# Moving GpSimd's indirect transfers to the head of its step, and the turn and output projection later in TensorE's, in a two-layer gated cross-attention kernel

## The chip, the cores and the metric

The kernel runs on the 8 cores of one Trainium2 chip (cores 0 to 3 on one die, 4 to 7 on the other). Every core gets the same program and the whole input, rolled so that its own four tiles of 128 tokens come first. The metric is the device time of the slowest core in microseconds.

## What is computed

The input has 32 sequences of 128 tokens, 128 wide, and a context of 77 rows of width 64 for each. Two layers of gated cross attention follow, each with a feed-forward part:

```python
x = x + tanh(g_xattn[0]) * xattn0(layernorm(x), ctx)   # 16 heads of 8, softmax over 77 keys
x = x + tanh(g_ffn[0]) * moe(layernorm(x))             # 8 experts, top 2, relu, 128 -> 512 -> 128
x = x + tanh(g_xattn[1]) * xattn1(layernorm(x), ctx)
x = x + tanh(g_ffn[1]) * peer(layernorm(x))            # product keys over 1024 experts, batch norm over all tokens
```

Attention, for one tile of 128 tokens:

```python
q = h @ Wq + bq;  k = ctx @ Wk + bk;  v = ctx @ Wv + bv
out = softmax(q @ k.T / sqrt(8)) @ v      # per head
y = concat(out) @ Wo + bo
```

## The kernel before

The program is written engine by engine, with semaphores by hand: the order of the code of an engine is the order of its instructions. Each attention layer is a loop of 32 steps, one for each tile; all engines have a function `step(tile)` of their own. In step t, TensorE makes the scores of tile t+1, transposes the probabilities of tile t (`probsT`, PT 0 to 2), multiplies them with the values of tile t (`values`, three parts), makes value rows of t+1 and keys and queries of t+2, and finishes tile t-1: it turns the normalised attention output (`turn_o`, L1009, reads On) and projects it (`output`, L1017, reads OTs). In layer 0 the router's work of earlier tiles is mixed in (`routing`, `turn`).

VectorE normalises the output of tile t-1 (`norm_sums` L1413 and `norm_outputs` L1420), takes the maxima of the scores of tile t+1 (`maximum`, L1385, one for each of two score banks), subtracts them (`shift`, L1396), and adds the projection of tile t-1 to X (`residual`, L1429). It also does layer statistics (L1538 and L1544 for the router, L1333 in layer 1). ScalarE copies results out of PSUM: `xk_evac` L723, `v_evac` L732, `pt_evac` L772, `ot_evac` L763, and does the exponentials (L750).

The PSUM bank B7 holds the values product of a tile, the turned output and the projection. So `values(tile, 0)` waits for `x_updated`, which `residual` of the tile before raises:

```python
pe.wait_ge(s["pt_evac"], g.t * NG + q + 1)
if q == 0:
    pe.wait_ge(s["v_evac"], g.t + 1)
    pe.wait_ge(s["v_rest"], g.t + 1)
    later(pe, s["x_updated"], g.t)
```

GpSimd's step makes the block-diagonal keys (`kbd`, L576), which wait for XK, then the rstd of tile t+3, and in layer 0 the output bias and the rstd for the router (`route_rstd`, L596 and L598, which wait for VectorE's L1544). At the end of its step in layer 0 it sends token numbers to their slots (`send`, L607, two indirect transfers for a tile, from step 8 on). In layer 1 it fetches two rows of expert output for each token of tile t+5 (`fetch`, L587, two indirect transfers), in the middle of its step, ahead of `centre` and `late_rstd` (L563, L553, L555), and in steps 8 to 23 it fills a part of an index table (`iota_part`, L568). Between the layers runs the mixture of experts, 71 blocks; after layer 1 the product-key part.

SyncE's own transfers (context rows, weights, rows of x) are issued by waits of their own and the change leaves them as they are.

Of the kernel before, what the change touches and what calls it, by code (L numbers as in the profile page):

```python
# [33 lines left out]
NG = 3  # L34
# [99 lines left out]
def build(nc, dram, out):  # L134

    with ExitStack() as ctx:
# [370 lines left out]
        def _(pool):  # L507
# [113 lines left out]
            for l in range(LAYERS):  # L621
# [24 lines left out]

                def step(tile):

                    if has(tile + 2):
                        kbd(tile + 2, l)  # L650
                    if has(tile + 3):
                        ln_rstd(tile + 3, l)
                    if l == 0:
                        add_output_bias(tile.t)
                        if tile.t >= 1:
                            route_rstd(tile.t - 1)
                        for t in sends_at(tile.t):
                            send(t)
                    if l == 1:
                        if tile.t + NF - 1 < TILES:  # L660
                            fetch(tile.t + NF - 1)
                        if tile.t >= CENTRE_LAG:
                            centre(tile.t - CENTRE_LAG)
                        if tile.t >= 1:
                            late_rstd(tile.t - 1)
                        if IOTA_AT <= tile.t < IOTA_AT + IOTA_PARTS:
                            iota_part(tile.t - IOTA_AT)
                attn_tiles(step)
                if l == 0:
                    route_rstd(TILES - 1)  # L670
                    for at in range(TILES, TILES + SEND_LAG + 1):
# [35 lines left out]
        def _(act):  # L707
# [8 lines left out]
            for l in range(LAYERS):  # L716
# [73 lines left out]
                def step(tile):  # L790
# [10 lines left out]
                    if not first(tile):  # L801
                        ot_evac(tile + -1)
# [4 lines left out]
                    pt_evac(tile, 1)  # L807
                    pt_evac(tile, 2)
# [111 lines left out]
        def _(pe):  # L920
            pe.wait_ge(s["consts_set"], 1)
            pe.wait_ge(s["first_loaded"], 16 * N_FIRST)
            for l in range(LAYERS):
# [163 lines left out]
                def step(tile):  # L1087
# [5 lines left out]
                    if not first(tile):  # L1093
                        turn_o(tile + -1)
# [6 lines left out]
                    probsT(tile, 1)  # L1101
                    probsT(tile, 2)
                    if not first(tile):
                        output(tile + -1)
# [8 lines left out]
                    if has(tile + 1):  # L1113
                        scores(tile + 1, 2)
                        scores(tile + 1, 3)
# [192 lines left out]
        def _(dve):  # L1308
# [66 lines left out]
            for l in range(LAYERS):  # L1375
# [73 lines left out]
                def step(tile):  # L1449
# [43 lines left out]
                    if l == 0:  # L1493
# [4 lines left out]
                        for c in groups_at(at, RANK_LAG):  # L1498
                            read_ranks(c)
                    if not first(tile):  # L1500
# [3 lines left out]
                    if l == 0 and at >= 3:  # L1504
                        largest(at - 3)
                    if has(tile + 1):
                        shift(tile + 1, 0)
                        maximum(tile + 1, 1)
# [570 lines left out]
```

## Time and profile before

| | us |
|---|---|
| time, median of 3 runs | 766.38 (764.83 to 768.62) |
| span of the profiled execution, slowest core (core 3) | 766.5 |
| spans of cores 0 to 3 | 756.6, 763.9, 757.8, 766.5 |
| spans of cores 4 to 7 | 729.3, 728.8, 724.8, 726.6 |
| TensorE busy on core 3 | 640.9 (84%) |
| VectorE busy | 560.0 (73%) |
| ScalarE busy | 440.2 (57%) |
| GpSimd busy | 412.4 (54%) |

A time is that of the slowest core. The span is the time between the first and the last instruction of a core in one profiled execution; here it stands 0.1 us from the median of the runs. The busy shares are means over stages that differ. The two attention layers on core 3 run from about 27 to 243 us and from about 442 to 654 us; the experts lie between them.

### The profile page before, as it was taken

What the parts mean: (1) busy time and instruction counts of PE and PEld (TensorE: products, weight loads), DVE (VectorE), ACT (ScalarE), POOL (GpSimd) and SP (SyncE); (2) the same over time, 40 slices, a digit from 0 to 9 for tenths busy, and PEclk for the clock granted to TensorE, in tenths of its full rate; (3) what the DMA queues carried; (4) which work ended last, traced back from release to release, by engine and by line L of the source; (5) the groups of instructions that cost most, each with busy time, mean ns of one, the idle gap of its engine ahead of it and who ended that gap; (6) DMA issues with size and microseconds to landing.
All of it is one profiled execution on the core that took longest, in us unless ns stands there. A gap on an engine that the chain in (4) does not pass through costs nothing.

```text
span 766.5 us, 20605 instructions; the slowest of 8 cores (724.8 to 766.5 us)
## 1 busy us (share of the span) xinstructions
PE 640.9 (84%) x6344; PEld 556.3 (73%) x6344; DVE 560.0 (73%) x2056; ACT 440.2 (57%) x1131; POOL 412.4 (54%) x666
## 2 busy tenths in 40 slices
PE   4999999999985069999995788999899999945757
PEld 3888887877774069999995677777777777623747
DVE  3789788888874456666664678888788888469993
ACT  2888877777762024444442577777777777212343
POOL 5344766676665555555552656677777653400603
PEclk9999999999995579999999799999999999956575
DMA  3222232310000012222242111222110100000000
GB/s 86 54 60 65 58 81 56 67 46 16 21 16 8 17 46 70 71 71 72 68 71 45 48 55 58 70 69 56 29 30 27 31 23 6 1 0 1 0 1 15
DMA packets 38397, 32.31 MB, mean 42 GB/s; under 512 B 8992, under 2 KB 32291, under 8 KB 38291
## 3 DMA queue, kind: packets, MB, share of 16 engines
q1 hardware_dynamic: 30928, 21.33, 10.7%
q0 software_dynamic: 6368, 8.89, 5.0%
q8 instruction: 55, 0.90, 0.5%
q10 hardware_dynamic: 995, 0.77, 0.4%
q14 instruction: 51, 0.42, 0.2%
HBM read 23.79 MB, written 7.18 MB: 40 GB/s over the span
## 4 chain that ended last, share of the span: by engine, by line
PE 55%; DVE 25%; issue 9%; another core or an unknown queue 4%; ACT 3%; POOL 1%; DVEq 1%; DMA 1%; SPq 0%; ACTq 0%; POOLq 0%
PE S L1149 9%; PE B L1160 8%; PE S L962 8%; DVE E L1396 5%; PE B L1017 4%; PE PT L979 4%; PE B L1001 4%; PE B L942 2%; PE B L1009 2%; DVE mx L1385 2%; DVE xn L1327 2%; PE B L943 2%; DVE On L1420 2%; PE B L933 2%
## 5 line engine op out<-in xcount | busy, mean ns | idle before, releaser
L962 PE MATMUL S<-Kbd,G 128*128 128x308 f32 x512 | 163.8, 444 | 2.2 <-ACT G L742 1.0
L742 ACT ACTIVATE G<-B,bq 32x128 f32<-32x128 f32 x256 | 91.9, 359 | 54.0 <-PE B L952 47.5
L617 POOL DMA_INDIRECT Xg<-x_rows,order x71 | 72.6, 1022 | 67.1 <-PE PT L1138 56.3
L1396 DVE TENSOR_TENSOR E<-S,mx 128x512 f32<-128x512 f32 (+1 forms) x256 | 108.4, 465 | 0.2
L1385 DVE TENSOR_REDUCE mx<-S 128x8 f32<-128x616 f32 x128 | 100.1, 782 | 9.7 <-PE S L962 7.4
L962 PEld LDWEIGHTS S<-Kbd,G 128*128 128x128 f32 x512 | 89.5, 194 | 23.7 <-issue 4.8
L772 ACT ACTIVATE PTs<-PT 128x512 f32<-128x512 f32 (+1 forms) x192 | 95.2, 522 | 18.2 <-PE PT L979 10.2
L750 ACT ACTIVATE E<-E 128x616 f32<-128x616 f32 x128 | 91.8, 717 | 6.8 <-DVE E L1396 2.6
L1001 PE MATMUL B<-Vbd,PTs 128*64 128x18 f32 x2048 | 81.7, 211 | 4.8 <-issue 3.0
L576 POOL TENSOR_TENSOR Kbd<-XK,hmask 128x308 f32<-128x308 f32 x64 | 45.1, 704 | 75.0 <-ACT XK L723 74.6
L1001 PEld LDWEIGHTS B<-Vbd,PTs 128*64 128x64 f32 x2048 | 72.9, 139 | 13.9 <-issue 7.8
L979 PE MATMUL PT<-ident,E 128*128 128x128 f32 x512 | 77.9, 275 | 1.5 <-ACT PTs L772 1.0
L587 POOL DMA_INDIRECT YG<-y_rows,slot_i x64 | 63.2, 988 | 28.5 <-issue 14.4
L1149 PE MATMUL S<-XT,w_now 128*128 128x128 f32 x568 | 76.9, 279 | 0.2
L1160 PE MATMUL B<-w,HT 128*128 x568 | 75.3, 276 | 1.4 <-DVE HT L1748 1.3
L979 PEld LDWEIGHTS PT<-ident,E 128*128 128x128 f32 x512 | 61.8, 142 | 14.8 <-ACT PTs L772 2.5
L607 POOL DMA_INDIRECT id_rows<-ids,row_u x64 | 63.9, 999 | 15.2 <-issue 15.2
L1149 PEld LDWEIGHTS S<-XT,w_now 128*128 128x128 f32 x568 | 70.7, 196 | 0.8 <-issue 0.8
L1160 PEld LDWEIGHTS B<-w,HT 128*128 128x128 f32 x568 | 69.2, 192 | 1.8 <-issue 1.8
L1748 DVE TENSOR_SCALAR HT<-S,b1T 128x128 f32<-128x128 f32 x142 | 43.3, 346 | 30.4 <-PE S L1149 18.7
L835 ACT ACTIVATE HT<-S,b1T 128x128 f32<-128x128 f32 x142 | 44.6, 364 | 33.3 <-issue 25.4
L827 ACT ACTIVATE XT<-PT 128x128 f32<-128x128 f32 x71 | 19.7, 278 | 60.7 <-PE PT L1138 60.3
(231 smaller groups left out, 1297.1 us busy)
## 6 DMA issues: line engine op xcount, KB each, us to landing
y_rows<-ysb SPq DMA_DIRECT2D x71, 64.0 KB
w<-in_w SPq DMA_DIRECT2D x16, 256.0 KB
ctxT<-in_ctxT SPq DMA_DIRECT2D x64, 58.0 KB
X<-in_x SPq DMA_DIRECT2D x8, 256.0 KB, 3.5
x_rows<-shared SPq DMA_DIRECT2D x32, 64.0 KB
Xg<-x_rows,order POOLq DMA_INDIRECT x71
id_rows<-ids,row_u POOLq DMA_INDIRECT x64
YG<-y_rows,slot_i POOLq DMA_INDIRECT x64
```

The costliest lines, as they stand in the source:

```text
L607: nc.gpsimd.indirect_dma_start(out=id_rows, out_offset=bass.IndirectOffsetOnAxis(ap=row_u[:, c, t:t + 1], axis=0), in_=ids[:, t:t + 1], in ...
L617: nc.gpsimd.indirect_dma_start(out=Xg[b % NX][:], out_offset=None, in_=x_rows, in_offset=bass.IndirectOffsetOnAxis(ap=order[:, b:b + 1], a ...
L742: cp = nc.scalar.activation(QZ[tile.par][rows, q, :], B6[rows, 0:P], ACT.Identity, bias=bq[l][rows, 0:1])
L750: nc.scalar.activation(e, e, ACT.Exp, scale=SCALE).then_inc(s["e_ready"], 1)
L772: nc.scalar.activation(PTs[q][0:rows, 0:blocks, :], PTB[b][0:rows, 0:blocks * P].rearrange("p (h n) -> p h n", h=blocks), ACT.Copy).then_i ...
L962: mm = nc.tensor.matmul(SB[b][:, q % 2, 0:QH * LK], QZ[tile.par][:, q, :], Kbd[tile.par][:].rearrange("p h k -> p (h k)"), start=True, sto ...
L979: tr = nc.tensor.transpose(bank[:, P * j:P * j + P], e[:, q // 2, P * j:P * j + P], ident[:])
L1001: mm = nc.tensor.matmul(B7[m:m + TOKM, cols], pT[:, j, m:m + TOKM], Vmain[tile.par][:, cols], start=(q == 0 and j == 0), stop=(q == 2 and ...
L1149: mm = nc.tensor.matmul([S0, S1][f // 2][:, b % 2, P * (f % 2):P * (f % 2) + P], w1_now[b % 2][:, P * f:P * f + P], XT[b % 2][:], start=Tr ...
L1160: mm = nc.tensor.matmul([B6, B7][b % 2][:, 0:D], HT[b % 2][:, f, :], w2[:].rearrange("p e f d -> p (e f d)")[:, bass.ds(e * DFF + f * D, D ...
L1385: nc.vector.tensor_reduce(m.rearrange("p (q h) -> p q h", q=2), sc, AX.X, ALU.max).then_inc(s["smax_ready"], 1)
L1396: sub = nc.vector.tensor_tensor(e, sc[:, :, :, k0:k1], mq[:, :, :, None].to_broadcast([P, 2, QH, k1 - k0]), ALU.subtract)
```

## The change

Three engines get another order, and GpSimd a new wait.

GpSimd: in layer 0 the sends that stood at the end of step t-1 stand at the head of step t; in layer 1 the fetch moves from the middle of the step to its head. Both are held until TensorE has finished the second of the three values products of tile t-1 (`pv_done`). TensorE: `turn_o` moves from behind PT 0 to behind PT 1, `output` from behind PT 2 to between the third and the fourth scores. ScalarE: `ot_evac` moves from behind PT 0 to behind PT 1. VectorE: `residual` moves from ahead of the first shift to behind the second maximum.

```diff
+                def after_values(tile):
+
+                    later(pool, s["pv_done"], (tile + l * TILES).t * NG - 1)
+
                 def step(tile):
 
+                    if l == 0:
+                        for n, t in enumerate(sends_at(tile.t - 1)):
+                            if n == 0:
+                                after_values(tile)
+                            send(t)
+                    elif tile.t + NF - 1 < TILES:
+                        after_values(tile)
+                        fetch(tile.t + NF - 1)
                     if has(tile + 2):
                         kbd(tile + 2, l)
...
-                        for t in sends_at(tile.t):
-                            send(t)
                     if l == 1:
-                        if tile.t + NF - 1 < TILES:
-                            fetch(tile.t + NF - 1)
...
-                    for at in range(TILES, TILES + SEND_LAG + 1):
+                    for at in range(TILES - 1, TILES + SEND_LAG + 1):
...
                     pt_evac(tile, 0)
-                    if not first(tile):
-                        ot_evac(tile + -1)
...
                     pt_evac(tile, 1)
+                    if not first(tile):
+                        ot_evac(tile + -1)
```

TensorE, a step of layer 0 before, from behind PT 0: the turn of On, the router's logits, value rows, keys (L931, L933), PT 1 and PT 2, the projection, third and fourth scores, the router's turn, queries; the values follow.

```order
L1009 MATMUL B<-ident,On 128x128
L1045 MATMUL B<-wr,shared 128x8
L942 MATMUL B<-wva,ctxT 128x128
L943 MATMUL B<-wva,ctxT 104x128
L931 MATMUL B<-ident,xn 128x128
L933 MATMUL B<-ctxT,wk 128x77
L976 MATMUL PT<-ident,E 104x128 x2
L979 MATMUL PT<-ident,E 128x128 x4
L1017 MATMUL B<-wo,OTs 128x128
L962 MATMUL S<-Kbd,G 128x308 x2
L1039 MATMUL B<-ident,shared 128x128
L952 MATMUL B<-XK,wq 128x128
```

The same stretch of TensorE's step in the changed program, whose lines are 8 further down (L1017 is now the turn, L1025 the projection).

```order
L1053 MATMUL B<-wr,shared 128x8
L950 MATMUL B<-wva,ctxT 128x128
L951 MATMUL B<-wva,ctxT 104x128
L939 MATMUL B<-ident,xn 128x128
L941 MATMUL B<-ctxT,wk 128x77
L984 MATMUL PT<-ident,E 104x128 x2
L1017 MATMUL B<-ident,On 128x128
L987 MATMUL PT<-ident,E 128x128 x4
L970 MATMUL S<-Kbd,G 128x308
L1025 MATMUL B<-wo,OTs 128x128
L970 MATMUL S<-Kbd,G 128x308
L1047 MATMUL B<-ident,shared 128x128
```

The turn stands behind PT 1, and the projection stands between the last two scores.

VectorE, the same place in layer 0 before: copy of the router's logits, residual (L1429), largest, first shift (L1396), second maximum (L1385), router statistics.

```order
L1405 TENSOR_TENSOR Vbd<-B,rmask 104x16x8
L1559 TENSOR_TENSOR lg<-B,br 128x8
L1429 TENSOR_TENSOR X<-B,X 128x128
L1564 MAX top<-lg 128x8
L1396 TENSOR_TENSOR E<-S,mx 128x512
L1396 TENSOR_TENSOR E<-S,mx 128x104
L1385 TENSOR_REDUCE mx<-S 128x8
L1538 BN_STATS st6r<-X 128x6
```

In the changed program, with L1438 as the residual.

```order
L1414 TENSOR_TENSOR Vbd<-B,rmask 104x16x8
L1569 TENSOR_TENSOR lg<-B,br 128x8
L1405 TENSOR_TENSOR E<-S,mx 128x512
L1405 TENSOR_TENSOR E<-S,mx 128x104
L1574 MAX top<-lg 128x8
L1394 TENSOR_REDUCE mx<-S 128x8
L1438 TENSOR_TENSOR X<-B,X 128x128
L1548 BN_STATS st6r<-X 128x6
```

The residual stands behind the second maximum, right ahead of the statistics that read its result.

GpSimd, a step of layer 1 with an iota before: the fetch (L587, two transfers) behind the rstd of tile t+3.

```order
L576 TENSOR_TENSOR Kbd<-XK,hmask 128x308
L536 TENSOR_TENSOR veps<-mv,lneps 128x1
L538 TENSOR_TENSOR rstd<-veps,mhalf 128x1
L587 DMA YG<-y_rows,slot_i 128x128 x2
L563 TENSOR_TENSOR XC<-xp,srow 128x128
L553 TENSOR_TENSOR vepsp<-mvp,lneps 128x1
L555 TENSOR_TENSOR rstdp<-vepsp,mhalf 128x1
L568 IOTA shared 128x512
```

In the changed program:

```order
L536 TENSOR_TENSOR veps<-mv,lneps 128x1
L538 TENSOR_TENSOR rstd<-veps,mhalf 128x1
L563 TENSOR_TENSOR XC<-xp,srow 128x128
L553 TENSOR_TENSOR vepsp<-mvp,lneps 128x1
L555 TENSOR_TENSOR rstdp<-vepsp,mhalf 128x1
L568 IOTA shared 128x512
L587 DMA YG<-y_rows,slot_i 128x128 x2
L576 TENSOR_TENSOR Kbd<-XK,hmask 128x308
```

The pair of transfers now stands behind everything else of the step before and ahead of the next step's Kbd.

## Rows read from the trace of the kernel before

**Rows 1.** Spans and mean granted TensorE clock of two cores.

```profile
core 3: 766.5 us, clock 0.913
...
core 5: 728.8 us, clock 0.909
```

**Rows 2.** Stretches of core 3: length, then busy time (instructions) of each engine.

```profile
core 3: us, PE busy (x) PEld busy (x) DVE busy (x) ACT busy (x) POOL busy (x), PEclk, DMA share, GB/s
...
77.50:217.60 140.10, 132.39 (x1488) 110.28 (x1485) 117.30 (x458) 109.61 (x282) 93.58 (x161) 1.00 0.21 48
441.60:625.00 183.40, 165.79 (x1870) 140.18 (x1871) 153.89 (x480) 137.05 (x338) 126.74 (x222) 1.00 0.16 46
56.62:62.90 6.28, 6.28 (x77) 5.48 (x73) 5.39 (x21) 5.35 (x15) 2.56 (x6) 1.00 0.20 49
630.13:636.15 6.02, 6.01 (x74) 5.22 (x70) 5.61 (x19) 5.26 (x14) 3.19 (x6) 1.00 0.05 13
```

**Rows 3.** The same view of core 5, its two attention layers.

```profile
27.10:225.40 198.30, 194.93 (x2268) 167.99 (x2266) 171.93 (x675) 161.05 (x421) 130.53 (x230) 0.98 0.21 52
422.10:616.40 194.30, 190.83 (x2207) 162.97 (x2204) 168.03 (x548) 155.29 (x390) 140.03 (x245) 1.00 0.16 45
```

**Rows 4.** Waits of core 3: engine, line, releaser: us in total, times, longest.

```profile
PE B L1009 <- DVE On L1420: 26.4, 40, 1.3
```

**Rows 5.** Timeline, core 3, clean step of layer 0: start, length, engine, line.

```profile
59.08 0.34 PE L933 MATMUL B<-ctxT,wk 65*128 65x77 f32 x2
59.09 0.27 ACT L763 ACTIVATE OTs<-B 128x128 f32<-128x128 f32 x1
...
59.70 0.45 ACT L732 ACTIVATE Vbd<-B 64x64 f32<-64x64 f32 x2
...
60.14 1.20 PE L962 MATMUL S<-Kbd,G 128*128 128x308 f32 x4
60.17 0.87 ACT L772 ACTIVATE PTs<-PT 104x256 f32<-104x256 f32 x2
...
61.18 0.27 PE L1039 MATMUL B<-ident,shared 128*128 128x128 f32 x1
...
61.49 0.79 DVE L1385 TENSOR_REDUCE mx<-S 128x8 f32<-128x616 f32 x1
...
61.61 0.65 PE L1001 MATMUL B<-Vbd,PTs 128*64 128x18 f32 x16
...
62.20 0.28 DVE L1538 BATCH_NORM_STATS2 st6r<-X 128x6 f32<-128x128 f32 x1
...
63.30 0.17 DVE L1544 BATCH_NORM_AGGREGATE mvr<-st6r 128x2 f32<-128x6 f32 x1
```

**Rows 6.** Timeline, core 3, a step of layer 0 with sends.

```profile
153.53 0.17 DVE L1544 BATCH_NORM_AGGREGATE mvr<-st6r 128x2 f32<-128x6 f32 x1
...
154.78 1.06 POOL L607 DMA_INDIRECT id_rows<-ids,row_u  x1 [0.17 <-issue]
...
155.43 0.34 PE L933 MATMUL B<-ctxT,wk 65*128 65x77 f32 x2
...
155.81 0.34 ACT L723 ACTIVATE XK<-B 128x205 f32<-128x205 f32 x1 [0.69 <-issue]
...
156.26 0.39 PE L1017 MATMUL B<-wo,OTs 128*128 128x128 f32 x2
...
157.80 0.29 DVE L1429 TENSOR_TENSOR X<-B,X 128x128 f32<-128x128 f32 x1 [0.55 <-PE B L1017]
...
158.28 0.65 PE L1001 MATMUL B<-Vbd,PTs 128*64 128x18 f32 x16
```

**Rows 7.** Timeline, core 5, a step of layer 0 with sends.

```profile
149.16 0.39 PE L1017 MATMUL B<-wo,OTs 128*128 128x128 f32 x2
...
150.06 0.27 DVE L1429 TENSOR_TENSOR X<-B,X 128x128 f32<-128x128 f32 x1
```

**Rows 8.** Timeline, core 3, a step of layer 1 with a fetch.

```profile
557.75 1.03 POOL L587 DMA_INDIRECT YG<-y_rows,slot_i  x1 [0.17 <-issue]
...
560.89 0.26 DVE L1413 RECIPROCAL rden<-B 128x16 f32<-128x16 f32 x1 [0.82 <-remote]
```

More of the change, by code:

```diff
@@ L1092, in step @@
                     probsT(tile, 0)
-                    if not first(tile):
-                        turn_o(tile + -1)
                     if l == 0:
@@ L1101, in step @@
                     probsT(tile, 1)
+                    if not first(tile):
+                        turn_o(tile + -1)
                     probsT(tile, 2)
-                    if not first(tile):
-                        output(tile + -1)
                     if l == 1 and (tile.t == SHIFT_AT or tile.t >= COV_LAG):
@@ L1114, in step @@
                         scores(tile + 1, 2)
+                    if not first(tile):
+                        output(tile + -1)
+                    if has(tile + 1):
                         scores(tile + 1, 3)
@@ L1499, in step @@
                             read_ranks(c)
+                    if has(tile + 1):
+                        shift(tile + 1, 0)
+                    if l == 0 and at >= 3:
+                        largest(at - 3)
+                    if has(tile + 1):
+                        maximum(tile + 1, 1)
                     if not first(tile):
@@ L1503, in step @@
                         residual(tile + -1)
[L1504 to L1508, printed above, removed]
                     if l == 1 and at == SHIFT_AT:
```

## Prediction

> **What bounds the kernel now.** I read the spans of the cores first. The metric is the slowest core, core 3, with 766.5 us, while core 5 runs the same program in 728.8 us [rows 1]. The granted clock is 0.91 on both, so the clock doesn't tell them apart. Second come the busy times by stretch. In both attention layers TensorE is the bound: a step of layer 0 without indirect transfers is 6.28 us long, all of it TensorE busy, and one of layer 1 is 6.02 us with 6.01 busy [rows 2]. While GpSimd's indirect transfers run, core 3 is slower: 20 steps of layer 0 take 140.1 us (7.00 each, 132.4 busy) and 26 steps of layer 1 take 183.4 us (7.05 each, 165.8 busy) [rows 2]. Core 5 takes 198.3 us for all 31 steps of layer 0 and 194.3 us for those of layer 1, 6.40 and 6.27 each [rows 3].
>
> Third come the waits: TensorE stands 26.4 us in front of the turn of the attention output (L1009), for On [rows 4]. The timeline says why. In layer 1 the pair of transfers starts at 557.75, the reciprocal that only needs the values product starts at 560.89, 3.14 us later, and On and its turn come behind it [rows 8]. In layer 0 the pair starts at 154.78; the output projection ends at 156.26+0.39 = 156.65, but the residual that waits for it starts at 157.80, 3.02 us after the pair's start [rows 6]. On core 5 the projection ends at 149.55 and its residual follows at 150.06 with no idle time [rows 7]. So on core 3's die what TensorE finishes after the pair starts is seen late, at about 3 us from the start. It is not all of it: the key product that ends at 155.43+0.34 = 155.77, 0.99 us from the start, has its copy XK running at 155.81 [rows 6]. I call this the **hold**: work of TensorE that ends between somewhere in 1.0 to 1.9 us (I take 1.4) and 3.0 us from a pair's start is seen at 3.0.
>
> **The change, part by part**, on the clean step of layer 0 that starts at 56.62 [rows 2, 5].
>
> (a) The turn leaves its place ahead of the value rows. That removes the wait for On: at most the 26.4 us of rows 4, and TensorE's own sum per step stays, since nothing is added.
>
> (b) The residual moves behind the second maximum on VectorE. The first values product of a tile may not start before the residual of the tile before it (it writes the same PSUM bank and waits for x_updated). So a chain closes that was not there: fourth scores, second maximum, residual, values. Scores end at 60.14+1.20 = 61.34; the maximum starts at 61.49 now and holds VectorE until 62.20, 0.71, before the next may start; the residual takes 0.29 (157.80 in rows 6); from its end at 158.09 to the values at 158.28 it is 0.19 [rows 6]. That is 61.34+0.02+0.71+0.29+0.19 = 62.55, where the values now start at 61.61 [rows 5]: TensorE stands **0.94 us in every step**, with transfers or without, on every core. In layer 1 the router's turn (L1039) between scores and query is missing, one pass of 128 columns. Four passes of 308 columns take 61.18-60.14 = 1.04, so this one takes about 0.11 (an estimate by columns), and the stall is about 1.05. This can't be hidden: the maximum needs the fourth scores, and behind them TensorE has only the query product.
>
> (c) ScalarE copies the turned output behind PT 1. From the key product's start (59.08) to the copies of V it is 0.62, to PT 1 0.47 more; the first of the two PT copies (0.87 together) gives way about 0.27 later, and the copy OTs takes 0.27: it ends 1.63 after the key product's start [rows 5]. TensorE reaches the projection's new place, between third and fourth scores, 60.14-59.08 = 1.06 after that start, less 0.22 for the projection (two passes), which is gone from there, plus 0.11 for the turn, which comes in, plus 0.52 for one of the two scores: 1.47. With 0.1 for the handoff TensorE waits about 0.2. A clean step then costs 6.28+0.94+0.2 = 7.4 us in layer 0, against 6.28, and about 6.02+1.05+0.2 = 7.3 in layer 1, against 6.02. In every fourth step of layer 1 the covariance product stands ahead of the third scores and covers the 0.2.
>
> (d) The transfers. The new wait is for the second values product, which ends about 0.5 us before the next step starts. But GpSimd comes to it late: ahead of it stand the two rstd instructions of the step before, which wait for VectorE's statistics at its step's end. In rows 6 the statistics start at 153.53 and the transfers at 154.78, 1.25 later. The statistics stand 63.30-61.49 = 1.81 behind the second maximum [rows 5], 2.0 with the residual between them; the next step starts 0.71+0.29+0.19 and the values' 62.90-61.61 = 1.29 behind it, 2.5. So the pair starts about 2.0+1.25-2.5 = 0.8 us into the next step, and later by an iota instruction in 16 steps of layer 1: no row here has its length, so between nothing and one transfer's 1.06 [rows 6]; I take the middle, 0.5, and 1.3 for the start. So the wait itself costs nothing; it is the place in the queue that decides. Kbd stands behind the pair now, but it waits for XK, which comes later still, and it is wanted a step later: nothing.
>
> With the hold (1.4 to 3.0 from the start) a pair at 0.8 catches what ends from 2.2 to 3.8 us into the step: the key product (59.08-56.62-0.11+0.34 = 2.7), PT 1 and the turn. They are seen at 3.8 instead of 2.7, and the whole ScalarE chain of (c), which has no slack, slides by 1.1. In iota steps (start 1.3, hold from 2.7) it is the turn (about 2.8) that is seen at 4.3; the copy then ends at 4.6 and not at 3.8, 0.8 later.
>
> **The sum on core 3**, against 766.5 us (the median of the runs is 766.38, the same within 0.1): 8 clean steps of layer 0 at +1.1: 9. 20 steps with sends from 7.00 to 7.4+1.1 = 8.5 in three of four and 7.4 in one, 8.2 on average: +24 (the excess of 7.00 over core 5's 6.40 is 0.6, that of layer 1's 7.05 over 6.27 is 0.8, so I take three of four sends as held). Layer 1: 16 iota steps from 7.05 to 7.3+0.7 = about 7.9: +13; 10 others from 7.05 to about 8.25: +12; the last five steps, without transfers, +1.2 each: +6. Together +64, and I take 1 off for the routing tail: **829 us**.
>
> **A rule weighed.** On core 3 the residual runs late behind a pair, on core 5 not [rows 6, 7]. The Trainium skill, SBUF — State Buffer, section "Who interferes with whom", says "DMA never contends with a compute engine", and that TensorE and ScalarE have ports of their own; core 5 agrees, core 3 does not. By it the hold would not be a matter of the transfers at all and terms with the hold would fall away; that is rival B.
>
> **Rivals.**
> B, no hold on the new places. The pair starts elsewhere, and what it delays may have slack. For it: core 5 shows none [rows 7], and in layer 0 the excess is already smaller than in layer 1. Against: 3.14 and 3.02 us in rows 8 and 6, in both layers, and the even 7.05 of 26 steps. Then only (b) and (c) count. Core 3: 9 + 20 x (7.4+0.1-7.00) = 10 + 26 x (7.4-7.05) = 9 + 6 = +34: 800 us. Core 5 is 728.8 + 31 x 1.1 + 31 x 1.2 less 5 for the On waits it has: 795. Lower bound with (c) at nothing: 800 - 11 = 788.
> C, the other side: faster. The removed wait for On and the hold are worth all of core 3's excess, and the chain of (b) is hidden. One mechanism: the residual is done before TensorE is through with turn and query, because VectorE gets wo_done and runs the maximum faster than I read. The excess is (766.5-728.8) = 38 us over 62 steps; so the stall of (b)+(c) would have to be under 0.6 us per step, where rows 5 give 0.94+0.2. If it were nothing: about 726 us.
> D, GpSimd reaches the wait in time and it binds. Then the pair starts about 0.2 us before the step, the hold ends 2.8 into it, and the first maximum, PT 0 and the key product are all seen there; PT 2 waits for the copy of PT 0 (2.8+0.6), which puts the step at about 7.9: +9, +18, +22, +6: 821 us. It would be the change doing what it says; the queue order speaks against it.
>
> **How the numbers follow.** A (hold on the new places) 0.53, 829 us; B 0.30, 800; D 0.06, 821; C 0.07, 726; within 0.5% of now (which about is what a measurement of this kernel can tell from no change) 0.04, if (b) is half of what I read and the hold is gone. Range: from B's lower bound 786 to A with every send held and 0.2 more per step, 844. C lies outside. Faster 0.07, same 0.04, slower 0.89.
>
> **What would show it.** TensorE's first values product (now L1001, the same product after) with idle time ahead of it, released by VectorE's X, about 0.9 us in every step: (b). No wait for On any more: (a). Idle time at the projection for OTs, 0.2 us in clean steps: (c), and 0.8 to 1.3 behind a pair on core 3 alone: the hold. Pairs starting 0.8 to 1.3 us after the step's first scores, idle time of GpSimd ahead of them being for the statistics and not for TensorE: (d). The two dies: under A they stay some 35 us apart, under B within 10. Wrong would be: steps at 6.3 us, or the values starting before the residual's wait matters.

## The result and the profile after

The changed kernel takes 808.17 us (median of 4 runs, 805.80 to 809.38), the kernel before 766.52 (4 runs): ratio 1.052, 95% interval 1.047 to 1.056. It is slower by 41.7 us. Some executions take some per cent longer because the clock of one die is lower in them; the ratios leave these out, and so do the two times given for split_changed, which had two such runs of four. Below, two cores of the profiled execution: span and granted TensorE clock.

```profile
core 3: 793.8 us, clock 0.920
...
core 7: 807.4 us, clock 0.921
```

Both dies take longer now than either did before: the medians are 791.0 us for cores 0 to 3 and 803.6 for cores 4 to 7, where they were 760.9 and 727.7. The slower die is the other one. Next, the stretches of core 7 in the form of rows 2: layer 0, layer 1, one clean step (one without indirect transfers) of layer 0 and one of layer 1.

```profile
28.70:268.34 239.64, 202.56 (x2257) 166.21 (x2255) 178.22 (x674) 164.10 (x419) 130.44 (x230) 0.98 0.16 43
468.40:694.60 226.20, 193.87 (x2198) 161.90 (x2196) 175.38 (x546) 156.25 (x388) 135.00 (x243) 1.00 0.14 38
57.20:64.73 7.53, 6.62 (x75) 5.43 (x74) 5.68 (x21) 5.46 (x14) 2.56 (x6) 1.00 0.29 88
674.81:682.12 7.31, 6.29 (x74) 5.14 (x71) 4.89 (x13) 5.18 (x14) 1.86 (x5) 1.00 0.00 0
```

The same two stretches of core 3 before the change, which the rows ahead of the prediction show only in part:

```profile
27.30:243.40 216.10, 201.03 (x2267) 168.69 (x2265) 173.97 (x676) 162.82 (x420) 130.54 (x230) 0.98 0.20 47
441.60:653.70 212.10, 193.08 (x2205) 163.39 (x2205) 176.78 (x549) 157.03 (x388) 136.98 (x245) 1.00 0.14 41
```

Layer 0 costs 239.64 - 216.10 = 23.5 us more, layer 1 226.20 - 212.10 = 14.1 more; the middle, the start and the end together make the other 3.3 of 807.4 - 766.5 = 40.9. TensorE's busy time over a whole layer is the same within 1.5 us in layer 0 and 0.8 in layer 1: the loss is idle time of TensorE, and the waits of core 7 name it. (PE is TensorE's matmuls, PEld its loads of weights, which run beside them.)

```profile
PE B L1009 <- DVE X L1438: 58.1, 61, 2.8
...
PEld B L1025 <- ACT OTs L771: 25.3, 38, 1.3
```

61 waits, 58.1 us: the first values product waits for the residual. Of the wait for On two places with 2.8 us together are left, at the ends of the two layers, where rows 4 had 40 with 26.4 us. The timeline of the clean step, which answers to rows 5:

```profile
59.59 0.27 ACT L771 ACTIVATE OTs<-B 128x128 f32<-128x128 f32 x1
...
59.91 0.49 PE L1025 MATMUL B<-wo,OTs 128*128 128x128 f32 x2
...
60.23 0.68 PE L970 MATMUL S<-Kbd,G 128*128 128x308 f32 x2
...
60.95 0.80 DVE L1394 TENSOR_REDUCE mx<-S 128x8 f32<-128x616 f32 x1 [0.43 <-PE S L970]
...
61.67 0.28 DVE L1438 TENSOR_TENSOR X<-B,X 128x128 f32<-128x128 f32 x1
...
62.10 0.65 PE L1009 MATMUL B<-Vbd,PTs 128*64 128x18 f32 x16 [0.85 <-DVE X L1438]
```

The chain reads downwards: fourth scores end at 60.91, second maximum from 60.95, residual from 61.67, values from 62.10. TensorE has had nothing to do since its query product (61.25). The step is 7.53 us (6.28 before), one of layer 1 is 7.31 (6.02 before), on core 3 and on core 7. On core 3 the steps with transfers are as long as those without. On both, every fourth step has more for TensorE to do (7.66 us in layer 0, 7.87 in layer 1, where the covariance product is in it). On core 7 some steps of layer 0 and its last three are longer still.

A step of core 7 in layer 0 with sends (first scores at 109.36) shows one way in which such an extra arises:

```profile
110.32 1.06 POOL L607 DMA_INDIRECT id_rows<-ids,row_u  x1 [0.18 <-issue]
...
111.64 0.95 POOL L607 DMA_INDIRECT id_rows<-ids,row_u  x1 [0.27 <-issue]
111.72 0.34 PE L941 MATMUL B<-ctxT,wk 65*128 65x77 f32 x2
...
111.89 0.39 PE L984 MATMUL PT<-ident,E 128*104 128x128 f32 x2
...
112.09 0.34 ACT L731 ACTIVATE XK<-B 128x205 f32<-128x205 f32 x1 [0.36 <-issue]
...
113.24 0.38 ACT L780 ACTIVATE PTs<-PT 104x256 f32<-104x256 f32 x1 [0.46 <-PE PT L987]
...
113.84 0.49 PE L1025 MATMUL B<-wo,OTs 128*128 128x128 f32 x2 [0.49 <-ACT OTs L771]
```

The pair starts 0.96 us into the step, where 0.8 was forecast. The key product ends at 112.06, 1.74 us behind the pair's start, and is seen at once (XK at 112.09). PT 1 ends at 112.28 (1.96) and its copy starts at 113.24 (2.92), though the copies of V were through at 112.78: 0.46 us lost. That is the hold, and its price here: the step is 7.96 us, 0.43 over a clean one, and the stall for the residual behind it is still 0.85.

More often it is the key product. In five steps, each the one of four with more to do, the pair starts later, at 1.17, and the key product ends 1.65 us behind it. Here is the first of them (first scores at 101.18):

```profile
102.35 1.06 POOL L607 DMA_INDIRECT id_rows<-ids,row_u  x1 [0.18 <-issue]
...
103.66 0.34 PE L941 MATMUL B<-ctxT,wk 65*128 65x77 f32 x2
...
104.50 0.34 ACT L731 ACTIVATE XK<-B 128x205 f32<-128x205 f32 x1 [0.94 <-PE B L941]
```

It ends at 104.00 and is copied from 104.50, 0.50 late and 2.15 us behind the pair's start. Of the 20 steps with sends seven lose 0.4 to 0.6 us (five by the key product, one by PT 1, one by the turn), three lose 0.2, and ten lose nothing, although their pairs start at much the same places, 0.96 to 1.24 us into the step.

In layer 1 the hold is there in some steps and costs nothing (core 7, an iota step):

```profile
623.88 1.03 POOL L587 DMA_INDIRECT YG<-y_rows,slot_i  x1 [0.17 <-PE S L970]
...
625.17 0.60 PE L987 MATMUL PT<-ident,E 128*128 128x128 f32 x4
...
627.19 0.60 ACT L780 ACTIVATE PTs<-PT 128x512 f32<-128x512 f32 x1 [0.90 <-PE PT L987]
...
628.54 0.65 PE L1009 MATMUL B<-Vbd,PTs 128*64 128x18 f32 x16 [0.96 <-DVE X L1438]
```

PT 2 ends at 625.77 and is copied from 627.19, at least 0.90 late (in five of the 26 steps with fetches it is late by 0.6 to 1.1). But the values behind it wait for X until 628.54 in any case: the new stall lies over the hold.

### The profile page after: what moved, and what is told of

The parts are those of the page before. It is cut to its first block, busy times and chain, and to the rows that moved or that the text cites. A ratio compares the mean times of both kernels' runs of the same rounds, so it can differ in the third digit from the quotient of the medians.

```text
span 807.4 us, 20654 instructions; the slowest of 8 cores (790.6 to 807.4 us)
## 1 busy us (share of the span) xinstructions
PE 644.8 (80%) x6344; PEld 553.9 (69%) x6344; DVE 564.9 (70%) x2056; ACT 441.5 (55%) x1131; POOL 412.2 (51%) x666
## 4 chain that ended last, share of the span: by engine, by line
PE 68%; DVE 14%; issue 10%; ACT 5%; DMA 1%; POOL 1%; another core or an unknown queue 1%; SPq 0%; ACTq 0%; DVEq 0%; POOLq 0%
PE S L970 16%; PE B L1009 8%; PE S L1158 8%; PE B L1169 8%; PE PT L987 6%; PE B L1025 3%; DVE mx L1394 3%; PE B L950 2%; PE B L1003 2%; DVE X L1438 2%; PE B L951 2%; PE B L941 2%; DVE i L1851 1%; PE B L1017 1%; PE PT L984 1%
## 5 line engine op out<-in xcount | busy, mean ns | idle before, releaser
L970 PE MATMUL S<-Kbd,G 128*128 128x308 f32 x512 | 174.8, 447 | 1.9 <-ACT G L750 1.0
L780 ACT ACTIVATE PTs<-PT 128x512 f32<-128x512 f32 (+1 forms) x192 | 100.7, 526 | 64.6 <-PE PT L987 53.0
L1009 PE MATMUL B<-Vbd,PTs 128*64 128x18 f32 x2048 | 82.1, 210 | 58.7 <-DVE X L1438 58.1
L1009 PEld LDWEIGHTS B<-Vbd,PTs 128*64 128x64 f32 x2048 | 75.0, 138 | 69.6 <-issue 60.8
L970 PEld LDWEIGHTS S<-Kbd,G 128*128 128x128 f32 x512 | 85.3, 196 | 15.2 <-issue 4.7
L587 POOL DMA_INDIRECT YG<-y_rows,slot_i x64 | 63.0, 984 | 30.7 <-DMA y_rows<-ysb 14.7
L1414 DVE TENSOR_TENSOR Vbd<-B,rmask 104x128 f32<-104x128 f32 x64 | 18.7, 292 | 55.6 <-ACT Vbd L740 38.8
```

What stands on the lines that cost most here:

```text
L780: nc.scalar.activation(PTs[q][0:rows, 0:blocks, :], PTB[b][0:rows, 0:blocks * P].rearrange("p (h n) -> p h n", h=blocks), ACT.Copy).then_i ...
L970: mm = nc.tensor.matmul(SB[b][:, q % 2, 0:QH * LK], QZ[tile.par][:, q, :], Kbd[tile.par][:].rearrange("p h k -> p (h k)"), start=True, sto ...
L1009: mm = nc.tensor.matmul(B7[m:m + TOKM, cols], pT[:, j, m:m + TOKM], Vmain[tile.par][:, cols], start=(q == 0 and j == 0), stop=(q == 2 and ...
```

## The experiments

Twelve kernels, each against the kernel before on the same chip (766.5 to 771.6 us there). Times are medians; the last kernel has only two runs, so no ratio. "Dies" are the medians of cores 0 to 3 and of cores 4 to 7 in the profiled execution.

| kernel | time, us | ratio to before, 95% interval | dies, us |
|---|---|---|---|
| before | 766.5 to 771.6 | 1 | 35 apart |
| as_changed | 809.5 | 1.050 (1.042 to 1.058) | 804.7, 792.0 |
| late_residual_only | 802.1 | 1.042 (1.031 to 1.052) | 790.2, 776.7 |
| mid_residual | 753.6 | 0.980 (0.972 to 0.987) | 744.6, 735.5 |
| old_transfers | 808.1 | 1.055 (1.043 to 1.067) | 804.7, 790.9 |
| moved_transfers_only | 752.5 | 0.977 (0.970 to 0.984) | 748.1, 720.8 |
| mid_residual_old_transfers | 751.2 | 0.975 (0.969 to 0.980) | 744.9, 738.3 |
| mid_residual_ot_first | 749.8 | 0.974 (0.965 to 0.982) | 740.6, 728.3 |
| direct_fetch | 742.4 | 0.963 (0.956 to 0.970) | 739.3, 721.2 |
| split_transfers | 734.9 | 0.952 (0.945 to 0.960) | 730.6, 720.5 |
| split_old_place | 733.0 | 0.951 (0.945 to 0.956) | see its text |
| split_mid_ot_first | 737.5 | 0.957 (0.951 to 0.963) | 735.0, 726.0 |
| split_changed | 799.0, 801.8 (two runs) | none | 794.9, 791.4 |

### The chain of the residual: taken out, and put in alone

mid_residual: the changed kernel, the residual one place further up on VectorE.

```diff
                     if has(tile + 1):
                         shift(tile + 1, 0)
                     if l == 0 and at >= 3:
                         largest(at - 3)
-                    if has(tile + 1):
-                        maximum(tile + 1, 1)
                     if not first(tile):
                         if l == 0 and at == 1:
                             dve.wait_ge(s["tanh_set"], 1)
                         residual(tile + -1)
+                    if has(tile + 1):
+                        maximum(tile + 1, 1)
```

> The changed kernel with one edit: VectorE's residual stands between the first shift and the second maximum instead of behind the second maximum. Theory (the chain fourth scores, second maximum, residual, values is what costs): the projection ends at 105.60 in the changed kernel, the first shift at 105.82, the second maximum cannot start before 106.16, so the residual (0.28) fits into VectorE's 0.26 of idle time. The 0.85 us of idle time ahead of the first values product in layer 0 and the 0.96 in layer 1 go, the 0.55 ahead of the projection stays. Steps of 6.7 (layer 0) and 6.35 (layer 1) on all cores: 808 - 31 x 0.85 - 31 x 0.96 = 752 us. Rival (the hold at the transfers' new place was only covered by that stall): one die keeps the values waiting for a late residual in the steps with transfers, 0.5 us in 52 steps: 778 us, the other die 740. Rival (VectorE becomes late by the residual): second maximum 0.2 later, ScalarE and GpSimd follow, steps 6.9 and 6.55: 764 us.

Measured 753.6 us, 54.6 below the changed kernel, where 56 were expected. Clean steps are 6.61 and 6.28 us (within 0.01), 0.92 and 1.03 less than 7.53 and 7.31. A step of layer 0 and one of layer 1 on core 7, the latter with a fetch:

```profile
58.36:64.98 6.62, 6.56 (x78) 5.40 (x74) 5.50 (x21) 5.35 (x15) 2.57 (x6) 1.00 0.10 25
581.30:587.58 6.28, 6.22 (x74) 5.11 (x70) 5.64 (x19) 5.18 (x14) 4.91 (x9) 1.00 0.13 34
```

The timeline of core 7 in the clean step of layer 0:

```profile
62.95 0.28 DVE L1438 TENSOR_TENSOR X<-B,X 128x128 f32<-128x128 f32 x1
...
63.46 0.80 DVE L1394 TENSOR_REDUCE mx<-S 128x8 f32<-128x616 f32 x1 [0.23 <-PE S L970]
```

The residual runs in VectorE's gap, and VectorE still waits for the scores behind it. The place of one operation, which TensorE's new order doesn't need, was the whole loss: the kernel with it elsewhere is 2.0% faster than the one before (interval 1.3 to 2.8%).

late_residual_only: the kernel before, with nothing but the residual moved.

```diff
-                    if not first(tile):
-                        if l == 0 and at == 1:
-                            dve.wait_ge(s["tanh_set"], 1)
-                        residual(tile + -1)
                     if l == 0 and at >= 3:
                         largest(at - 3)
                     if has(tile + 1):
                         shift(tile + 1, 0)
                         maximum(tile + 1, 1)
+                    if not first(tile):
+                        if l == 0 and at == 1:
+                            dve.wait_ge(s["tanh_set"], 1)
+                        residual(tile + -1)
```

> The kernel before with one edit: the residual behind the second maximum, as in the changed kernel; transfers, turn, projection as before. Theory: the chain by itself makes the clean steps 6.28+0.94 = 7.2 and 6.02+1.05 = 7.05, and the residual comes so late in the step that a late sight of the projection (3.0 us after the pair's start) no longer matters: both dies at about 725 + 31 x 0.94 + 31 x 1.0 = 785 us. Rival (hold and chain add): the die that the transfers slow (756 to 766 us before) gets the whole 60 on top: 820 to 825 us, the other 785. Rival (the chain costs nothing when the projection is early): 766 us as before.

The clean steps are 7.20 and 6.98 us, the expected 0.92 and 0.96 above 6.28 and 6.02, and the waits of core 7 name the chain:

```profile
PE B L1001 <- DVE X L1429: 55.8, 60, 1.4
```

Cores 4 to 7 come out at 776.7 (785 expected). Cores 0 to 3 do not follow: 787 on two of them, 793 and 799 on the others. Part of that is the clock. On core 3 a stretch was granted 0.60 (third number from the right), that is for the most part the lower level of 1.2 GHz; in the 3 us before it TensorE was busy for 1.29 us, at 1.00:

```profile
101.50:104.50 3.00, 1.29 (x6) 0.61 (x4) 2.31 (x10) 2.38 (x8) 1.83 (x4) 1.00 0.64 121
104.50:107.00 2.50, 2.42 (x41) 2.41 (x42) 1.75 (x9) 2.25 (x5) 0.92 (x3) 0.60 0.71 220
```

The rest is the hold, which I had expected to vanish. In some steps the key product is caught (core 3):

```profile
130.28 1.06 POOL L607 DMA_INDIRECT id_rows<-ids,row_u  x1 [0.18 <-issue]
...
131.71 0.34 PE L933 MATMUL B<-ctxT,wk 65*128 65x77 f32 x2
...
133.19 0.34 ACT L723 ACTIVATE XK<-B 128x205 f32<-128x205 f32 x1 [1.53 <-PE B L933]
```

It ends at 132.05, 1.77 us behind the pair's start, and XK starts at 133.19, 1.14 us late; three of these steps last 8.5 us where the other die has 7.40. So here the hold does add to the residual's stall in layer 0, on the path that leads through the keys and the scores. That is the price that the prediction gave a caught key product, 1.1 us, in another kernel than the one it was for.

### The transfers: old place, new place

old_transfers: the changed kernel with GpSimd's part undone. moved_transfers_only: the kernel before with GpSimd's part alone. The first, cut to the places that matter:

```diff
                     if l == 0:
                         for n, t in enumerate(sends_at(tile.t - 1)):
-                            if n == 0:
-                                after_values(tile)
                             send(t)
-                    elif tile.t + NF - 1 < TILES:
-                        after_values(tile)
-                        fetch(tile.t + NF - 1)
...
                     if l == 1:
+                        if tile.t + NF - 1 < TILES:
+                            fetch(tile.t + NF - 1)
```

In layer 0 the sends stay where they are: the end of one step and the head of the next are the same place in GpSimd's queue. moved_transfers_only is the other way round, GpSimd's part put into the kernel before.

> The changed kernel with GpSimd's transfers as in the kernel before: no wait for the values, in layer 1 behind the rstd of tile t+3; TensorE, ScalarE and VectorE as changed. Theory (the place of the transfers costs nothing in this order): 808 us within 1%, steps 7.53 and 7.31. In layer 0 GpSimd's queue order is the same with and without the move, only the wait goes. Rival (the new place is what hides the hold in layer 1): the old place brings back what it cost before on one die, 0.5 to 0.7 us in 26 steps: 822 us. Rival (the wait or the new place costs): under 800 us.

808.1 us, as with the transfers moved: in the changed order their place in layer 1 is worth nothing, and neither is the new wait, which this kernel doesn't have.

> The kernel before with GpSimd's part of the change alone: transfers at the head of the step, held until the second values product. Theory (the new place is harmless in layer 1, the old one is not): layer 0 stays (same queue order), the 26 fetch steps of layer 1 on the slower die fall from 7.03 to about 6.4, and the waits for On go: 766 - 26 x 0.6 = 750 us. Rival (a pair costs what it costs wherever it stands in this order, because TensorE's work seen late is only another one): 766 us within 1%. Rival (the new place is worse: scores, PT and key product are seen late one behind the other): 26 x 0.5 more: 780 us.

752.5 us, 2.3% faster than before (interval 1.6 to 3.0%; 750 expected). The wait for On on core 3 falls from 26.4 to 9.5 us. Layer 1 on core 3 falls from 212.10 to 198.00:

```profile
443.70:641.70 198.00, 192.00 (x2207) 163.69 (x2205) 169.78 (x549) 154.82 (x390) 137.52 (x244) 1.00 0.16 44
```

So GpSimd's part of the change is a gain in the order of before.

mid_residual_old_transfers is the third order with the transfers at their old place.

```diff
-                            if n == 0:
-                                after_values(tile)
                             send(t)
-                    elif tile.t + NF - 1 < TILES:
-                        after_values(tile)
-                        fetch(tile.t + NF - 1)
...
                     if l == 1:
+                        if tile.t + NF - 1 < TILES:
+                            fetch(tile.t + NF - 1)
                         if tile.t >= CENTRE_LAG:
                             centre(tile.t - CENTRE_LAG)
```

> The changed kernel with the residual between first shift and second maximum, and GpSimd's transfers in the places of the kernel before, without the new wait. Against the kernel before, TensorE's turn and projection, the copy OTs and the residual stand later. Theory (a turn behind PT 1 waits for no On, wherever the pair stands, since On seen late in the step still comes before it): the same time as with the transfers moved, 754 us within 1%; the TensorE and ScalarE parts of the change and the transfers' part are two ways to the same 14 us and do not add. Rival (in layer 1 the pair in the middle of the step lets the projection or the residual be seen late): 766 to 775 us.

751.2 against 753.6 us: the same. A later turn takes away the wait for On, an earlier transfer most of it, and the gain of 2.0 to 2.5% is had once.

### The copy OTs first

```diff
-                    pt_evac(tile, 1)
                     if not first(tile):
                         ot_evac(tile + -1)
+                    pt_evac(tile, 1)
```

> The changed kernel with the residual between first shift and second maximum, and ScalarE's copy OTs ahead of its first PT copy of the step's second part instead of behind it. Theory (the 0.55 us of idle time ahead of the projection is the wait for OTs, and 0.28 of it is the PT copy in front): steps of 6.61 go to 6.33 in layer 0, 6.28 to 6.02 in layer 1; 753.6 - 62 x 0.27 = 737 us. Rival (something else is last right behind, for instance the second maximum or the values' wait for the PT copy, which is now 0.28 later): 753 us within 0.5%. Rival (the slower die sees the turn late, 2.2 to 3.0 us after the pair's start, and the copy behind it has less slack): 745 us on cores 0 to 3, 725 on the others.

Clean steps fall from 6.61 to 6.34 as the theory said, and cores 4 to 7 from 735.5 to 728.3. But steps with sends take 6.46 and more, and the slower die gains 4 us only: 749.8 us, a miss by 13. With the rival's 745 and 725 it fits better, which speaks for a copy without slack on the die of the hold; no run tests that by itself. By the intervals it can't be told from mid_residual.

### What the hold is

as_changed repeats the changed kernel beside others.

> The changed kernel as it is, beside the others of this group: which die loses time to the transfers. In its first trace it was cores 4 to 7 (extra steps of 8.0 in layer 0 and a tail of 10.8), in the kernel before and in four variants cores 0 to 3. If the die belongs to the program, cores 4 to 7 stand 10 us above the others again; if it belongs to the chip or the execution, it is cores 0 to 3 here, as in the kernel before on the same chip. The time is 808 us within 0.5% either way.

809.5 us, and now cores 0 to 3 are the slower die (804.7 against 792.0), as in the kernel before on that chip. In the first measurement it was cores 4 to 7. So the die doesn't belong to the program. In its trace the same five steps of layer 0 have the key product seen 0.5 late (8.1 to 8.2 us each); of the smaller losses some fall on other steps.

direct_fetch takes the indirect addressing out of layer 1's transfers.

```diff
                 for c in range(2):
-                    nc.gpsimd.indirect_dma_start(
-                        out=YG[t % NF][:, c, :], out_offset=None, in_=y_rows,
-                        in_offset=bass.IndirectOffsetOnAxis(ap=slot_i[:, c * TILES + t:c * TILES + t + 1], axis=0))\
-                        .then_inc(s[f"y_fetched{t % NF}"], 16)
+                    nc.gpsimd.dma_start(YG[t % NF][:, c, :], y_rows[(2 * t + c) * P:(2 * t + c + 1) * P, :])\
+                        .then_inc(s[f"y_fetched{t % NF}"], 16)
```

> The kernel before, in layer 1 with GpSimd's two indirect transfers for a tile replaced by two direct ones of the same size from the same memory, in the same place (the rows fetched are then not those of the tile's experts: the output leaves the selection out). Theory (what holds up the sight of TensorE's work is GpSimd making the descriptors of indirect transfers): the fetch steps of layer 1 on cores 0 to 3 fall from 7.03 to about 6.1, waits for On vanish, layer 0 stays: 766 - 26 x 0.9 = 743 us. Rival (any transfer that GpSimd issues does it, or the data itself): 7.0 in layer 1, 766 us.

742.4 us, as expected. Layer 1 of core 3, and then of core 7:

```profile
438.00:627.60 189.60, 188.07 (x2206) 163.69 (x2204) 167.41 (x548) 155.51 (x390) 117.06 (x245) 1.00 0.17 46
```

```profile
419.40:609.00 189.60, 188.06 (x2206) 163.67 (x2204) 167.42 (x548) 155.92 (x390) 117.04 (x245) 1.00 0.17 46
```

Both are 189.60 long and all but 1.5 us of that is TensorE busy; core 3 had 212.10 before. The bytes, the memory and the place in GpSimd's order are the same: 212.10 - 189.60 = 22.5 us go with the indirect form. The better die gains too, but little: core 5 had 194.30 in layer 1 before [rows 3]. GpSimd itself takes 1.15 us for the direct pair, half of what the indirect one takes:

```profile
502.16 1.15 POOL L587 DMA_DIRECT2D YG<-y_rows  x2
```

This run changes more than the form of the address: the rows are read in their order in memory, and GpSimd is free about 1.1 us earlier. The next two runs keep the indirect form and the rows.

split_transfers keeps them indirect, and sets the two of a pair apart (on moved_transfers_only):

```diff
-                            send(t)
+                            send(t, (0,))
...
-                        fetch(tile.t + NF - 1)
+                        fetch(tile.t + NF - 1, (0,))
...
                         add_output_bias(tile.t)
+                        for t in sends_at(tile.t - 1):
+                            send(t, (1,))
...
                             centre(tile.t - CENTRE_LAG)
+                        if tile.t + NF - 1 < TILES:
+                            fetch(tile.t + NF - 1, (1,))
```

> The kernel before with GpSimd's part of the change, and the two transfers of a pair set apart: the first at the head of the step, the second behind the output bias (layer 0) or behind centre (layer 1), some 3 us later. In the traces what TensorE finishes is seen late only from about 1.3 us after the pair's start, which is when the second transfer starts, up to 3.0. Theory (the second transfer right behind the first is what holds): nothing is seen late, steps 6.3 and 6.0 on both dies, 752 - 20 x 0.8 - 26 x 0.4 - 5 in the tail = 721 us. Rival (each transfer has its own hold, now at two places): both dies as before or worse, 752 to 780 us. Rival (hold only for what ends in a window fixed to each start, half as long): 735 us.

734.9 us, 4.8% faster than before. The two transfers of a pair now start 2.6 to 3.1 us apart. Layer 1 of core 3, then of core 7:

```profile
428.00:619.40 191.40, 189.29 (x2206) 163.33 (x2203) 169.43 (x548) 155.33 (x390) 138.29 (x244) 1.00 0.18 45
```

```profile
420.90:611.30 190.40, 188.53 (x2206) 163.53 (x2204) 167.69 (x548) 155.94 (x390) 139.25 (x244) 1.00 0.17 45
```

The hold is nearly gone in layer 1. In layer 0 steps with sends still take up to 6.8 us on core 3 (6.3 to 6.6 on core 7), so a single transfer seems to have a small hold of its own; the 735 of the second rival is the number that came out, and the theory's 721 was too low.

split_old_place asks whether the new place is needed for that:

```diff
                         add_output_bias(tile.t)
+                        for t in sends_at(tile.t - 1):
+                            send(t, (1,))
...
                         for t in sends_at(tile.t):
-                            send(t)
+                            send(t, (0,))
...
-                            fetch(tile.t + NF - 1)
+                            fetch(tile.t + NF - 1, (0,))
...
                             iota_part(tile.t - IOTA_AT)
+                        if tile.t + NF - 1 < TILES:
+                            fetch(tile.t + NF - 1, (1,))
```

> The kernel before with no other change than the two transfers of a pair set apart: in layer 1 the first where the pair stood, the second at the end of GpSimd's step, in layer 0 the second behind the next step's output bias; no wait for the values. Theory (pairs back to back are the cost, their place hardly): 735 to 740 us, near the 734.9 of the moved and separated transfers. Rival (the new place gives 14 us by itself, with or without setting apart): 750 us.

733.0 us (735 to 740 expected). Cores 0 to 3 take 724 to 732 us in the runs of the median, cores 4 to 7 717 to 722. So the new place isn't needed: setting the two apart gives 4.9% with the first where it was and no wait, and 4.8% with it moved.

split_mid_ot_first sets them apart in the order of mid_residual_ot_first.

> The variant with the residual in the middle and OTs copied first (749.8 us; 728 on cores 4 to 7, 745 on cores 0 to 3), with the two transfers apart. Theory (what is left between its dies is the pairs): cores 0 to 3 come down to 730, and the time is 728 to 733 us, as or a little below the transfers apart in the order of before (734.9), because a late sight of the values product has slack in front of the turn. Rival (single transfers still hold up to 1.1 us each, and OTs has no slack here): 740 us.

737.5 us, where 728 to 733 were expected and the rival said 740: a gain of 12, and nothing over the order of before. split_changed does it in the changed order.

> The changed kernel with the two transfers of a pair apart, the second behind the output bias (layer 0) or behind centre (layer 1). Theory (two transfers back to back are the whole of what the slower die loses in the changed order: steps of 8.0 in layer 0 and the tail): both dies near the faster one of now, 791 to 796 us; the stall of 0.85 to 0.96 us per step for the residual stays on all cores. Rival (a transfer in the middle of the step delays what stands behind it on GpSimd and with it the key product's consumer): 808 us or above.

It takes 799.0 and 801.8 us, 6 to 10 below the changed kernel, and the dies are 3.5 apart where they were 12.7. No step with separated sends is caught any more in layer 0 (7.53, and 7.66 each fourth, on core 3 too). The sends behind the last step still come back to back. The stall of the residual is untouched. The theory was right in kind and 3 to 6 us too low.

## Why the prediction was right or wrong

The direction and the range held; 829 us was 21 too many. The step that failed is the hold.

**(a)** Right: 2.8 us of the wait for On are left on core 7. What it is worth, net of the later projection and the later residual, shows in mid_residual_old_transfers: 2.5%.

**(b)** Right, and the step that decides. Forecast 0.94 and 1.05 us per step on every core; the idle time is 0.85 and 0.96, and taking the chain out gives back 0.92 and 1.03. Two runs, one that removes it and one that has nothing else, bracket it.

**(c)** Right in kind, too small in layer 0: against the order of before a clean step is 6.61 - 6.28 = 0.33 longer, not 0.2; in layer 1 it is 6.28 - 6.02 = 0.26. (The 0.55 us ahead of the projection is idle time of the weight loads; most of it runs beside the third scores and is not all lost.) Layer 0's 28 steps ahead of the last three come out at 7.53 us, each fourth at 7.66, where 7.4 was forecast: 4.5 us together. Layer 1's steps are 7.31, as forecast, but seven with the covariance product are 7.87, forecast at 7.3 like the others: 4 us. That makes 8.5 us that the sum had not.

**(d)** Right for the start of the pair (0.8 and 1.3 forecast; 0.96 or 1.17, and 623.88 - 622.53 = 1.35 measured) and for the wait, which costs nothing (old_transfers).

**The hold** is the step that failed: it was put at +1.1 us for three of four sends in layer 0 and at +0.7 to +0.95 for every fetch in layer 1, 16 + 19 = 35 us. Measured its cost is 0 in layer 1 and on the better die, 0.4 to 0.6 us in seven of the send steps of core 7 and 0.2 in three, 4 us together. The end of layer 0, where many sends come back to back, takes 7.5 us more on core 7 than on core 3:

```profile
244.26:268.34 24.08, 16.59 (x183) 13.71 (x181) 12.40 (x55) 10.54 (x27) 14.74 (x21) 0.84 0.04 8
```

```profile
240.01:256.59 16.58, 13.46 (x184) 10.96 (x182) 12.18 (x55) 10.33 (x27) 12.64 (x17) 1.00 0.05 11
```

Of these 7.5 us 16.59 - 13.46 = 3.1 are longer busy time of TensorE: it was granted 0.84 there, between its two levels, and had stood idle for 2.84 us early in the stretch. The rest is waiting. So the sum without the hold is 829 - 35 = 794 us, and core 3, which had none, took 793.8. That close it is by luck: the 8.5 us of (c) were missing, and the end of layer 0 took 9 us less than before (16.58 against the 25.72 of core 3 before, in the row below), where the prediction had taken 1 off. The two misses cancel.

```profile
217.68:243.40 25.72, 18.46 (x196) 14.94 (x196) 13.30 (x57) 10.76 (x28) 16.16 (x23) 0.81 0.05 10
```

Three things were wrong in the reasoning. First, the hold was put on every pair or on three of four. The 7.05 us of layer 1 that the prediction calls even is a mean: core 3's steps with fetches lay between 6.1 and 7.9 us. Two neighbours and one with the covariance product:

```profile
545.37:551.50 6.13, 6.13 (x74) 5.17 (x70) 5.80 (x19) 5.17 (x14) 3.99 (x9) 1.00 0.08 22
551.50:558.99 7.49, 6.17 (x74) 5.18 (x70) 5.60 (x19) 5.29 (x14) 5.44 (x10) 1.00 0.10 28
566.01:573.91 7.90, 7.06 (x82) 6.07 (x79) 6.05 (x20) 5.29 (x14) 5.95 (x10) 1.00 0.12 32
```

Second, its bounds of 1.4 and 3.0 us came from a few rows, of which the onset was bounded only between 1.0 and 1.9. In the changed kernel the key product that ends at 1.74 escapes, the one at 1.65 is caught but seen at 2.15 already, and the turn of the iota steps (1.45) escapes. So a held step loses about 0.5 us and not 1.1. Third, in layer 1 what is caught is PT 2. It leads to the values by another branch than the residual does, and the two meet in the same wait: PT 2 is seen 0.9 us late and the values wait for X even later. Slack of 0.96 us on that branch has to be taken off before anything is added. In layer 0 the caught results lie ahead of the projection, on the residual's own path, and there the hold does add to the stall.

A smaller slip is in the sums: B's lower bound is 800 - 11 = 789 us, where the text has 788 and the range starts at 786.

Of the rivals, B (no hold on the new places, 800 and 795 us) was nearest, and the dies ended 12.6 us apart, near its 10 and far from A's 35. It was near in cost and half right in its reason: the hold is there, in the traces of the slower die in both layers, but what it delays in layer 1 has slack, as B said it may. It had core 3 at 800 us and core 5 at 795; core 3 took 793.8, and the slower die was that of core 5, with 804.3 there. C, that the slower die's whole excess can be had, came true in no order of this change, and nearly in split_old_place.

The weighing of the Trainium skill (SBUF — State Buffer, section "Who interferes with whom", "DMA never contends with a compute engine") ends between the two. TensorE's and ScalarE's instructions are not longer while a pair runs (in the held steps above the copies PTs and XK have their usual 0.38 and 0.34 us), which agrees with it. What comes late is the start of whoever waits for TensorE, up to 1.1 us in the rows above, and the direct transfers of the same bytes in layer 1 don't do it. So here the rule held for the length of the work, and an indirect transfer was still not free.

## What to carry to other kernels

When an operation is moved behind another that waits for the bound engine, follow what the bound engine will wait for next: a chain that closes through two engines costs every step, and here that place of one instruction cost 55 us. Before two stalls are added, look how they lie: one behind the other on the same path they add, on two branches that meet in one wait only the later one counts. And a part of a change that shows nothing may be worth something elsewhere: the transfers' move gives 2.3% in the order of before, and nothing under the stall or with the later turn.

## What was not expected of the hardware

Two indirect transfers of GpSimd back to back (1.06 and 0.95 us, the second 1.3 behind the first) let other engines see some of TensorE's results late, in the rows above at 2.2 to 3.3 us from the first one's start, on one die and hardly on the other; on which, changed between measurements of the same program. Direct transfers of the same size in layer 1 didn't, and indirect ones 2.6 us or more apart hardly did. Separating them is worth 4.9% of the kernel.

Open is which results are caught: in one step of late_residual_only a key product that ends 1.77 us behind the start is seen 1.14 late, in the changed kernel one at 1.74 is seen at once and one at 1.65 is seen 0.50 late. The five steps with the late key product are the same in both traces of the changed kernel, so for these it is not chance from run to run. Open is also by what mechanism the sight is late, and why it is mostly on one die.
